# Scan stage of a two-layer conv and state-space kernel: the dt spreads of a tile issued ahead of its outer products on TensorE

## The chip, the cores and the metric

The kernel runs on one core of one Trainium2 chip. Its time is the device time of one execution in microseconds (us); the median of three runs is quoted. A profile is one further execution, recorded by the hardware profiler. Engines are named as the profile names them: PE is TensorE (PEld its weight loads), DVE is VectorE, ACT is ScalarE, POOL is GpSimd, SP is the engine that issues the DMAs.

## What is computed

Layer 0 is a routed window attention with an MLP on an input of 8 x 56 x 56 x 256 values. Layer 1, where the change lies, is a selective scan over the 3,136 positions of each of 8 images, with 512 channels (Dn) and 64 states (N) per channel. Cut to its core:

```python
dt = softplus(dt_raw @ w_dt + dt_bias)
A = -exp(A_log)

def step(h, inp):
    xt, dtt, Bt, Ct = inp
    dA = exp(dtt[:, :, None] * A)
    h = dA * h + (dtt * xt)[:, :, None] * Bt[:, None, :]
    y = einsum('bdn,bn->bd', h, Ct)
    return (h, y)
```

After the scan come a skip term, a layernorm, a projection and the residual. All inputs and outputs are float32.

## The kernel before, in words

The program runs six phases one after the other: `phase_qkv`, `phase_route`, `phase_attention`, `phase_steps` (convolution, dt, B, C), `phase_scan` (L1393) and `phase_out`. Only `phase_scan` is touched.

**Tiling of the scan.** The 128 partitions hold 2 images x 64 states, and the 8 images make 4 pairs (`PAIRS_B`). Time is cut into 49 blocks of 64 tokens (`NTB`, `TB`), a block into 4 steps of 16 tokens (`NST`, `TS`), the channels into 16 groups of 32 (`NDG`, `GD`). A *unit* is one channel group in one block, so there are 49 x 16 = 784 units. A unit has 8 *tiles* (`NJ`), j = 0 to 7: step j // 2, and two of the four image pairs, by j % 2. In all that is 6,272 tiles. Tiles 2i and 2i + 1 are called a *pair of tiles* below.

**What a tile costs each engine.** The five engines run the same nest (`block_of_tokens`, then u, then j), each with its own instruction list written out by hand, and meet at semaphores:

- PE, `outer` (L1709): 8 bf16 matmuls form the term (dt x) B of the tile in PSUM bank j % 2 of `wB_ps` (L1723), after a wait until DVE has scanned the tile before last in that bank (`scanned`). Then 2 float32 matmuls (4 records in the trace) add the product `g0` of decay and carried state in the first column (L1729), and `wB_ready` tells DVE.
- PE, `spread` (L1734): 2 bf16 matmuls of 512 columns spread the dt of 4 channels of the **next** unit over the state partitions (L1741), one into each of the two banks of `dt_ps`. Each waits until ACT has used the spread before last (`dA_ready`, as its bank is the same). The 16 spreads (`FILLS`) for the next unit go with the 8 tiles of this one, two per tile (`FPJ`).
- PE, `contract` (L1744): with each odd tile 32 records of float32 matmuls contract the states of an earlier pair of tiles with C (L1755).
- ACT, `decay` (L1786): four exponentials per tile (two per spread) turn the spreads into `dA` of the next unit (L1794). `dA` has two buffers, by the unit's parity. Before the first exponential for a unit ACT therefore waits, in the same instruction, for `scanned` to say that every tile of the unit that last used the buffer is done:

```python
for f in range(first, last):
    act.wait_ge(dt_spread, FILLS * unit + f + 1)
    if f == 0:
        wait(act, scanned, NJ * (unit - 1))
```

  `unit` is the next unit here, so the wait is for all tiles ahead of the current unit. At even tiles ACT then copies a contraction out of PSUM (`take_fan`, L1805).
- POOL, `start_tile`: forms `g0` (L1594) and clears the first column of `dA` (L1596). For tile 0 of a unit it waits for all 16 spreads' exponentials of that unit (L1586). Between these it folds outputs.
- DVE, `scan` (L1688): one scan instruction over 128 x 1024 elements per tile. It waits for `wB_ready` and for POOL's clearing.
- SP issues the loads of `x_diag` (released when PE has ended the last tile of the previous unit), of `dt_rows` (released when the spreads of a unit are all issued and done), and the stores of y.

**Order around the change.** On PE a tile's work stands as `outer`, `spread`, and at odd tiles `contract`. The blocks run in a hardware loop of two blocks per turn.

Of the kernel before, what the change touches and what calls it, by code (L numbers as in the profile page):

```python
# [63 lines left out]
def wait(eng, semaphore, value):  # L64

    if not isinstance(value, int) or value > 0:
        eng.wait_ge(semaphore, value)
# [1325 lines left out]
def phase_scan(nc, a, DTR, XR, BR, CTR, Y):  # L1393
    with ExitStack() as ctx:
# [75 lines left out]
        def run(eng, block_of_tokens):  # L1470

            block_of_tokens(0, 0, True)
            with eng.Fori(0, (NTB - 3) // 2) as i:
                block_of_tokens(2 * i + 1, 1, True)
                block_of_tokens(2 * i + 2, 0, True)
            block_of_tokens(NTB - 2, 1, True)
            block_of_tokens(NTB - 1, 0, False)
# [222 lines left out]
        @block.tensor  # L1700
        def _(pe):
            pe.wait_ge(s_ready, NREADY)
            pe.wait_ge(a_capped, 2)
            for t in range(DT):
                last = nc.tensor.transpose(fan_ps[:, 0, t * P:(t + 1) * P],
                                           A_log[:, t, :, :].rearrange("p h n -> p (h n)"), ident[:, :])
            last.then_inc(a_turned, 1)

            def outer(tb, v, u, j):  # L1709

                unit = NDG * tb + u
                K, st, half = NJ * unit + j, j // 2, j % 2
                if j == 0:
                    pe.wait_ge(x_loaded[u % 2], 16 * NTAU * (unit // 2 + 1) if isinstance(unit, int)
                               else 8 * NTAU * (unit - u % 2) + 16 * NTAU)
                    if u == 0:
                        pe.wait_ge(bc_loaded[v], 8 * NBC * (tb - v) + 16 * NBC)
                wait(pe, scanned, K - 1)
                for i in range(HP):
                    p = HP * half + i  # L1720
                    by_time = wB_ps[:, j % 2, i, :].rearrange("p (d t) -> p t d", t=TS)
                    for tg in range(NTG):
                        nc.tensor.matmul(by_time[:, NTAU * tg:NTAU * tg + NTAU, :],  # L1723
                                         b_rows[v][:, NTG * st + tg, p, :],
                                         x_diag[u % 2][:, :, NTG * st + tg, p, :],
                                         start=tg == 0, stop=False, skip_group_check=True)
                pe.wait_ge(g0_ready, K + 1)
                for i in range(HP):
                    last = nc.tensor.matmul(wB_ps[:, j % 2, i, :].rearrange("p (d t) -> p d t", t=TS)[:, :, 0],  # L1729
                                            ident[:, :], g0[:, j % RING, i, :], start=False, stop=True,  # L1730
                                            skip_group_check=True)
                last.then_inc(wB_ready, 1)

            def spread(unit, v, first, last):  # L1734

                if first == 0:
                    pe.wait_ge(dt_loaded[v], 8 * (unit - v) + 16)
                for f in range(first, last):
                    wait(pe, dA_ready, FILLS * unit + f - 1)
                    d = f * DPF % QD  # L1740
                    nc.tensor.matmul(dt_ps[:, f % 2, :, :], pick[:, f * DPF // QD, :],  # L1741
                                     dt_rows[v][:, d:d + DPF, :], start=True, stop=True).then_inc(dt_spread, 1)

            def contract(tb, v, u, st):  # L1744

                q = NST * (NDG * tb + u) + st
                pe.wait_ge(scanned, 2 * q + 2)
                wait(pe, fan_taken, q - 1)
                if isinstance(q, int) and q == 0:
                    pe.wait_ge(a_exp, 1)  # L1750
                if u == 0 and st == 0:
                    pe.wait_ge(c_ready, tb + 1)
                for x in range(NTG):
                    for p in range(PAIRS_B):
                        last = nc.tensor.matmul(  # L1755
                            fan_ps[32 * p:32 * p + 32, st % 2, 0:GD * NTAU],
                            c_cols[v][:, NST * p + st, x, :, :].rearrange("k h t -> k (h t)"),
                            hs[:, (2 * st + p // HP) % RING, p % HP, :, NTAU * x:NTAU * x + NTAU],
                            start=x == 0, stop=x == NTG - 1)
                last.then_inc(fanned, 1)  # L1760

            def block_of_tokens(tb, v, more):
                for u in range(NDG):
                    first = isinstance(tb, int) and tb == 0 and u == 0
                    for j in range(NJ):
                        outer(tb, v, u, j)
                        if u + 1 < NDG or more:
                            spread(NDG * tb + u + 1, (u + 1) % 2, FPJ * j, FPJ * j + FPJ)
                        if j % 2 and j >= 3:
                            contract(tb, v, u, (j - 3) // 2)  # L1770
                        elif j == 1 and u > 0:
                            contract(tb, v, u - 1, NST - 1)
                        elif j == 1 and not first:
                            contract(tb - 1, 1 - v, NDG - 1, NST - 1)

            spread(0, 0, 0, FILLS)
            run(pe, block_of_tokens)
            contract(NTB - 1, 0, NDG - 1, NST - 1)

# [362 lines left out]
```

## Time and profile before

| | us |
|---|---|
| median of three runs (26523.7 to 26542.58) | 26523.91 |
| the profiled execution's own time | 26546.99 |
| its span, first to last instruction | 26544.6 |
| phases ahead of the scan | about 9,700 |
| scan stage, first to last scan instruction | 9,704.8 to 24,724.3 |
| phase after it | about 1,800 |

| engine | busy us, whole span | share |
|---|---|---|
| PE | 23214.7 | 87% |
| PEld | 16814.3 | 63% |
| DVE | 19303.8 | 73% |
| ACT | 14201.3 | 53% |
| POOL | 8959.4 | 34% |

The mean granted TensorE clock over the span was 0.929 of full speed. Busy time of PE is from modelled ends of pipelined matmuls, so that a matmul's record can reach past the start of the next; where PE is followed below, it is by the starts of its instructions. The timeline merges neighbours of one kind on one engine into a row with their count, and gives in brackets the idle time ahead of the first and what ended it.

### The profile page before, as it was taken

To read this page: it belongs to the slowest core of one execution; us is meant where nothing else is said; L and a number is where in the kernel's file an instruction comes from. 1 tells how busy PE (TensorE), PEld (TensorE's weight loads), DVE (VectorE), ACT (ScalarE), POOL (GpSimd) and SP (SyncE) were. 2 spreads that over 40 slices of the span, in tenths; PEclk is the share of its full clock that TensorE was granted. 3 is DMA by queue.
4 is the path that set the end of the run, shared out by engine and by line. 5 is a ranking of instruction groups with operands and counts; after the bars stand their busy time and mean duration, and the time that the engine had idled before them with its cause. 6 is when DMAs were issued, how large, how long until landed. Compare 5 with 4: busy or idle time off the path is not lost. (4 is left out here: it accounts for less than half of the span.)

```text
span 26544.6 us, 666713 instructions
## 1 busy us (share of the span) xinstructions
PE 23214.7 (87%) x228292; PEld 16814.3 (63%) x228292; DVE 19303.8 (73%) x16762; ACT 14201.3 (53%) x35615; POOL 8959.4 (34%) x24623
## 2 busy tenths in 40 slices
PE   8777777777777779999999999999999999999766
PEld 5455555553333347777777777777777777777433
DVE  4566666663222249999999999999899999999422
ACT  3344444443333346666666666666666666666211
POOL 0000000001111135555555555555455555555211
PEclk9888888888888889999999999999999999999887
DMA  4322222223444531111111111111111111111222
GB/s 149 102 73 73 73 74 75 73 73 72 81 84 83 85 55 29 29 28 29 29 28 29 29 30 29 28 29 28 28 29 29 28 29 29 29 29 28 72 85 83
DMA packets 3475062, 1389.93 MB, mean 52 GB/s; under 512 B 2792505, under 2 KB 3293370, under 8 KB 3471563
## 3 DMA queue, kind: packets, MB, share of 16 engines
q1 hardware_dynamic: 3471563, 1345.32, 21.2%
q8 instruction: 1946, 31.88, 0.5%
q14 instruction: 1553, 12.72, 0.2%
HBM read 862.66 MB, written 482.15 MB: 51 GB/s over the span
## 5 line engine op out<-in xcount | busy, mean ns | idle before, releaser
L1688 DVE TENSOR_TENSOR_SCAN s_hs<-s_dA,s_wB_ps 128x1024 f32<-128x1024 f32 x6272 | 14002.4, 2274 | 1054.8 <-PE s_wB_ps L1729 1041.4
L1794 ACT ACTIVATE s_dA<-s_dt_ps,s_A_sb 128x256 f32<-128x256 f32 x25088 | 9846.5, 478 | 4900.9 <-PE s_dt_ps L1741 4895.0
L1723 PE MATMUL s_wB_ps<-s_x_diag,s_b_rows 72*128 72x128 bf16 x50176 | 6629.1, 313 | 126.7 <-issue 98.3
L1723 PEld LDWEIGHTS s_wB_ps<-s_x_diag,s_b_rows 72*128 72x128 bf16 x50176 | 5142.6, 130 | 1538.9 <-issue 753.5
L1741 PE MATMUL s_dt_ps<-s_dt_rows,s_pick 72*128 72x512 bf16 x12544 | 4289.0, 387 | 82.2 <-DMA s_dt_rows<-DTR 34.7
L1729 PE MATMUL s_wB_ps<-s_g,s_ident 128*128 128x32 f32 x25088 | 3670.2, 270 | 0.0
L1729 PEld LDWEIGHTS s_wB_ps<-s_g,s_ident 128*128 128x128 f32 x25088 | 3569.9, 203 | 130.3 <-POOL s_g L1594 129.7
L1755 PE MATMUL s_fan_ps<-s_hs,s_c_cols 128*32 128x128 f32 x100352 | 3438.5, 278 | 1.0 <-DVE s_hs L1688 1.0
L1755 PEld LDWEIGHTS s_fan_ps<-s_hs,s_c_cols 128*32 128x32 f32 x100352 | 2580.8, 110 | 747.5 <-issue 581.9
L1594 POOL TENSOR_TENSOR s_g<-s_dA,s_hs 128x64 f32<-128x64 f32 x4704 | 2032.9, 432 | 2183.9 <-DVE s_hs L1688 1498.6
L1610 POOL TENSOR_TENSOR s_own<-s_fan,s_mask 128x128 f32<-128x128 f32 x3136 | 1251.4, 399 | 3296.6 <-ACT s_fan L1805 3296.6
L1283 PE MATMUL p_cv_ps<-p_x_halo,p_conv_diag 128*128 128x440 f32 (+1 forms) x4032 | 1649.6, 574 | 715.0 <-DMA p_x_halo<-XI 692.7
L1741 PEld LDWEIGHTS s_dt_ps<-s_dt_rows,s_pick 72*128 72x128 bf16 x12544 | 1538.1, 140 | 994.2 <-ACT s_dA L1794 952.8
L1596 POOL TENSOR_TENSOR s_dA<-s_dA 128x64 f32<-128x64 f32 x6272 | 1887.6, 301 | 491.2
L1283 PEld LDWEIGHTS p_cv_ps<-p_x_halo,p_conv_diag 128*128 128x128 f32 x4032 | 820.9, 205 | 1549.2 <-issue 1353.1
L940 ACT ACTIVATE b_probs<-b_scores,b_neg_max 128x256 f32<-128x256 f32 x1568 | 720.7, 472 | 2016.6 <-DVE b_neg_max L697 2016.6
L685 DVE SCALAR_TENSOR_TENSOR b_lepe<-b_v_halo,b_lepe_k,b_lepe 128x432 f32<-128x432 f32 (+2 forms) x2688 | 1607.8, 668 | 0.0
L694 DVE TENSOR_REDUCE b_row_max<-b_scores 128x4 f32<-128x1024 f32 x392 | 478.9, 1222 | 985.2 <-PE b_scores L794 984.2
L794 PE MATMUL b_scores<-b_k_sel,b_q_blk 128*128 128x256 f32 x3136 | 926.2, 445 | 254.2 <-DMA b_k_sel<-KT 146.6
L659 POOL TENSOR_TENSOR b_rstd<-b_var_eps,b_half 112x4 f32<-112x4 f32 x56 | 57.0, 1017 | 3165.0 <-DVE b_var_eps L98 3165.0
L1210 POOL TENSOR_TENSOR p_dts<-p_dt_rest,p_dts 128x1792 bf16<-128x1792 f32 x56 | 200.8, 3585 | 2628.9 <-ACT p_dts L1372 2628.9
L858 PE MATMUL b_tail_ps<-b_w_sb,b_hid 128*112 128x256 f32 x3584 | 897.6, 408 | 98.4 <-ACT b_hid L967 98.4
(188 smaller groups left out, 21397.0 us busy)
## 6 DMA issues: line engine op xcount, KB each, us to landing
s_x_diag<-XR SPq DMA_DIRECT2D x3136, 72.0 KB
b_k_sel<-KT SPq DMA_DIRECT2D x1568, 64.0 KB, 1.8
b_v_sel<-VN SPq DMA_DIRECT2D x1568, 64.0 KB, 2.2
DTR<-p_dts SPq DMA_DIRECT2D x168, 448.0 KB, 4.6
s_dt_rows<-DTR SPq DMA_DIRECT2D x784, 96.0 KB
p_x_halo<-XI SPq DMA_DIRECT2D x56, 1120.0 KB, 8.4
XI<-b_xi SPq DMA_DIRECT2D x56, 896.0 KB, 4.0
XG<-p_xg SPq DMA_DIRECT2D x56, 896.0 KB, 8.1
```

Source lines behind the costliest of these rows:

```text
L685: step = nc.vector.scalar_tensor_tensor(grid, src, tap, grid, ALU.mult, ALU.add)
L794: last = nc.tensor.matmul(scores[:, j // 2, (j % 2) * NKEY:(j % 2 + 1) * NKEY], q_blk[u][:, i, j // 2, 2 * (j % 2):2 * (j % 2) + 2, :], k_ ...
L1283: step = nc.tensor.matmul(cv_ps[:, t % 2, :T].rearrange("p (h w) -> p h w", w=W)[:, :, lo:hi], conv_diag[:, CK * y + x, t, :], x_halo[b % ...
L1594: nc.gpsimd.tensor_tensor(g0[:, j % RING, :, :], head, state, ALU.mult).then_inc(g0_ready, 1)
L1596: nc.gpsimd.tensor_tensor(head, head, head, ALU.subtract).then_inc(dA_cut, 1)
L1610: nc.gpsimd.tensor_tensor(own[:, :, :], fan[st % 2][:, :, :], mask[:, :].rearrange("p (d t) -> p d t", d=1).broadcast_to([P, GD, NTAU]), A ...
L1688: nc.vector.tensor_tensor_scan(flat(hs[:, j % RING, :, :, :]), flat(dA[u % 2][:, st, HP * half:HP * half + HP, :, :]), wB_ps[:, j % 2, :, ...
L1723: nc.tensor.matmul(by_time[:, NTAU * tg:NTAU * tg + NTAU, :], b_rows[v][:, NTG * st + tg, p, :], x_diag[u % 2][:, :, NTG * st + tg, p, :], ...
L1729: last = nc.tensor.matmul(wB_ps[:, j % 2, i, :].rearrange("p (d t) -> p d t", t=TS)[:, :, 0], ident[:, :], g0[:, j % RING, i, :], start=Fa ...
L1741: nc.tensor.matmul(dt_ps[:, f % 2, :, :], pick[:, f * DPF // QD, :], dt_rows[v][:, d:d + DPF, :], start=True, stop=True).then_inc(dt_sprea ...
L1755: last = nc.tensor.matmul(fan_ps[32 * p:32 * p + 32, st % 2, 0:GD * NTAU], c_cols[v][:, NST * p + st, x, :, :].rearrange("k h t -> k (h t) ...
L1794: step = nc.scalar.activation(dA[u % 2][:, :, :, d, :].rearrange("n s p t -> n p s t"), dt_ps[:, f % 2, i, :].rearrange("n (p s t) -> n p ...
```

## The change

In PE's loop over tiles the two spreads of a tile stand ahead of its outer products instead of behind them. No instruction is added or removed, and the lists of the other four engines are the same.

```diff
                     for j in range(NJ):
-                        outer(tb, v, u, j)
                         if u + 1 < NDG or more:
                             spread(NDG * tb + u + 1, (u + 1) % 2, FPJ * j, FPJ * j + FPJ)
+                        outer(tb, v, u, j)
                         if j % 2 and j >= 3:
                             contract(tb, v, u, (j - 3) // 2)
```

The first place is on PE, inside the hardware loop, where one unit ends and the next begins: the last spreads and the contraction of tile 7, then tile 0. Before:

```order
L1741 MATMUL s_dt_ps<-s_dt_rows,s_pick 128x512 [waits s_dA_ready]
L1747 ISA
L1755 MATMUL s_fan_ps<-s_hs,s_c_cols 32x128 [waits s_fan_taken,s_scanned]
L1755 MATMUL s_fan_ps<-s_hs,s_c_cols 32x128 x15
L67 ISA [waits s_x_loaded1]
L1723 MATMUL s_wB_ps<-s_x_diag,s_b_rows 128x4x32 [waits s_scanned]
L1723 MATMUL s_wB_ps<-s_x_diag,s_b_rows 128x4x32 x7
L1727 REGISTER_ALU
L1729 MATMUL s_wB_ps<-s_g,s_ident 128x32 [waits s_g0_ready]
L1729 MATMUL s_wB_ps<-s_g,s_ident 128x32
L1737 ISA
L67 ISA [waits s_dt_loaded0]
```

With the change, the same place:

```order
L1755 MATMUL s_fan_ps<-s_hs,s_c_cols 32x128 [waits s_fan_taken,s_scanned]
L1755 MATMUL s_fan_ps<-s_hs,s_c_cols 32x128 x15
L1737 ISA
L67 ISA [waits s_dt_loaded0]
L1741 MATMUL s_dt_ps<-s_dt_rows,s_pick 128x512 [waits s_dA_ready] x2
L67 ISA [waits s_x_loaded1]
L1723 MATMUL s_wB_ps<-s_x_diag,s_b_rows 128x4x32 [waits s_scanned]
L1723 MATMUL s_wB_ps<-s_x_diag,s_b_rows 128x4x32 x7
L1727 REGISTER_ALU
L1729 MATMUL s_wB_ps<-s_g,s_ident 128x32 [waits s_g0_ready]
```

The spreads of tile 0 now stand in front of its outer products and of the wait for `x_diag`; those of tile 7 have moved ahead of the outer products of tile 7 and so no longer stand in front of the contraction.

The second place is what follows on PE with the change, tile 1, the first odd tile of the unit:

```order
L67 REGISTER_ALU
L1741 MATMUL s_dt_ps<-s_dt_rows,s_pick 128x512 [waits s_dA_ready]
L67 REGISTER_ALU
L1741 MATMUL s_dt_ps<-s_dt_rows,s_pick 128x512 [waits s_dA_ready]
L1723 MATMUL s_wB_ps<-s_x_diag,s_b_rows 128x4x32 [waits s_scanned]
L1723 MATMUL s_wB_ps<-s_x_diag,s_b_rows 128x4x32 x7
L1727 REGISTER_ALU
L1729 MATMUL s_wB_ps<-s_g,s_ident 128x32 [waits s_g0_ready]
L1729 MATMUL s_wB_ps<-s_g,s_ident 128x32
```

Moved here are the outer products of tile 1, which DVE needs: they now stand behind two spreads, each of which waits for an exponential of tile 0's spreads on ACT.

The third is ACT, whose list is the same before and after; it is shown for the waits of the first exponentials for a new unit:

```order
L1794 ACTIVATE s_dA<-s_dt_ps,s_A_sb 128x4x4x16 [waits s_scanned,s_dt_spread]
L1794 ACTIVATE s_dA<-s_dt_ps,s_A_sb 128x4x4x16
L1794 ACTIVATE s_dA<-s_dt_ps,s_A_sb 128x4x4x16 [waits s_dt_spread]
L1794 ACTIVATE s_dA<-s_dt_ps,s_A_sb 128x4x4x16
L1805 ACTIVATE s_fan<-s_fan_ps 128x128 [waits s_own_ready,s_fanned]
```

Nothing moved here; only what the first row waits for is reached at another time.

## Rows read from the trace of the kernel before

**Rows 1.** Windows by stage: bounds, length, busy us of each engine, granted clock, DMA, GB/s.
```profile
0.00:9700.00 9700.00, 7238.73 (x36113) 4454.13 (x36113) 4793.74 (x10042) 3771.77 (x6910) 983.62 (x660) 0.87 0.36 83
9700.00:24727.00 15027.00, 14841.18 (x188123) 11646.99 (x188127) 14002.44 (x6272) 10130.10 (x28200) 7752.54 (x23899) 0.98 0.12 29
```

**Rows 2.** Timeline of one regular pair of tiles: start, us, engine, line, operation, count, idle.
```profile
20005.39 0.60 PE L1741 MATMUL s_dt_ps<-s_dt_rows,s_pick 72*128 72x512 bf16 x2
...
20005.74 0.43 POOL L1594 TENSOR_TENSOR s_g<-s_dA,s_hs 128x64 f32<-128x64 f32 x1 [0.80 <-DVE s_hs L1688]
20005.75 4.46 DVE L1688 TENSOR_TENSOR_SCAN s_hs<-s_dA,s_wB_ps 128x1024 f32<-128x1024 f32 x2 [0.16 <-PE s_wB_ps L1729]
20005.81 1.57 ACT L1794 ACTIVATE s_dA<-s_dt_ps,s_A_sb 128x256 f32<-128x256 f32 x4 [1.38 <-PE s_dt_ps L1741]
20005.83 1.03 PE L1723 MATMUL s_wB_ps<-s_x_diag,s_b_rows 72*128 72x128 bf16 x8
...
20007.07 0.76 PE L1741 MATMUL s_dt_ps<-s_dt_rows,s_pick 72*128 72x512 bf16 x2
...
20007.43 0.10 PEld L1741 LDWEIGHTS s_dt_ps<-s_dt_rows,s_pick 72*128 72x128 bf16 x1 [0.29 <-ACT s_dA L1794]
20007.49 1.57 ACT L1794 ACTIVATE s_dA<-s_dt_ps,s_A_sb 128x256 f32<-128x256 f32 x4
...
20007.75 1.08 PE L1755 MATMUL s_fan_ps<-s_hs,s_c_cols 128*32 128x128 f32 x32
```

**Rows 3.** Timeline of the first tile of the next unit, same columns.
```profile
20008.77 1.05 PE L1723 MATMUL s_wB_ps<-s_x_diag,s_b_rows 72*128 72x128 bf16 x8
20009.31 0.34 POOL L1594 TENSOR_TENSOR s_g<-s_dA,s_carry 128x64 f32<-128x64 f32 x1 [1.29 <-ACT s_dA L1794]
...
20010.18 0.60 PE L1741 MATMUL s_dt_ps<-s_dt_rows,s_pick 72*128 72x512 bf16 x2
...
20010.54 4.47 DVE L1688 TENSOR_TENSOR_SCAN s_hs<-s_dA,s_wB_ps 128x1024 f32<-128x1024 f32 x2 [0.33 <-PE s_wB_ps L1729]
...
20010.68 1.57 ACT L1794 ACTIVATE s_dA<-s_dt_ps,s_A_sb 128x256 f32<-128x256 f32 x4 [1.63 <-PE s_dt_ps L1741]
```

**Rows 4.** Timeline of DVE: the scans up to the next unit's first.
```profile
20019.87 4.46 DVE L1688 TENSOR_TENSOR_SCAN s_hs<-s_dA,s_wB_ps 128x1024 f32<-128x1024 f32 x2 [0.17 <-PE s_wB_ps L1729]
20024.49 4.46 DVE L1688 TENSOR_TENSOR_SCAN s_hs<-s_dA,s_wB_ps 128x1024 f32<-128x1024 f32 x2 [0.16 <-PE s_wB_ps L1729]
20029.29 4.46 DVE L1688 TENSOR_TENSOR_SCAN s_hs<-s_dA,s_wB_ps 128x1024 f32<-128x1024 f32 x2 [0.33 <-PE s_wB_ps L1729]
```

**Rows 5.** What ended the idle time before ACT's exponentials (L1794): us, times.
```profile
  PE s_dt_ps L1741: 4895.0, 3183
  DVE s_hs L1688: 1.5, 1
```

**Rows 6.** Timeline of PE: one stall, columns as Rows 2.
```profile
10343.93 1.04 PE L1723 MATMUL s_wB_ps<-s_x_diag,s_b_rows 72*128 72x128 bf16 x8 [1.51 <-DMA s_x_diag<-XR]
```

**Rows 7.** Timeline of DVE around the same stall.
```profile
10334.71 4.46 DVE L1688 TENSOR_TENSOR_SCAN s_hs<-s_dA,s_wB_ps 128x1024 f32<-128x1024 f32 x2 [0.17 <-PE s_wB_ps L1729]
...
10353.36 2.29 DVE L1688 TENSOR_TENSOR_SCAN s_hs<-s_dA,s_wB_ps 128x1024 f32<-128x1024 f32 x1 [3.04 <-PE s_wB_ps L1729]
...
10361.23 4.46 DVE L1688 TENSOR_TENSOR_SCAN s_hs<-s_dA,s_wB_ps 128x1024 f32<-128x1024 f32 x2 [2.43 <-PE s_wB_ps L1729]
10365.86 2.29 DVE L1688 TENSOR_TENSOR_SCAN s_hs<-s_dA,s_wB_ps 128x1024 f32<-128x1024 f32 x1 [0.16 <-PE s_wB_ps L1729]
```

**Rows 8.** Windows of 30 us after a PE stall, columns as Rows 1: four of eleven.
```profile
10343.93:10373.93 30.00, 29.77 (x303) 23.17 (x303) 21.36 (x10) 16.23 (x45) 12.21 (x39) 0.77 0.13 33
...
20808.35:20838.35 30.00, 29.93 (x317) 23.80 (x318) 22.76 (x11) 16.47 (x46) 13.19 (x42) 0.83 0.13 35
23259.42:23289.42 30.00, 29.52 (x373) 23.40 (x374) 26.82 (x13) 19.35 (x54) 15.23 (x48) 1.00 0.12 35
23569.07:23599.07 30.00, 29.53 (x360) 23.33 (x360) 25.45 (x13) 18.92 (x54) 14.62 (x46) 0.94 0.12 33
```

## The prediction
> **What bounds the kernel now.** I read the windows by stage first. The scan stage takes 15,027 of 26,545 us, and in it DVE is busy for 14,002 us with 6,272 scans while PE is nominally busy for 14,841 [rows 1]. Two engines that full mean that the order of their meetings decides, so I went to the timeline of one pair of tiles and walked it by starts.
>
> A regular pair takes 4.62 us, of which DVE works 4.46 and idles 0.16 for PE's outer products [rows 2, 4]. Call the moment at which PE starts an even tile's spreads 0 (20005.39). ACT starts its four exponentials at 0.42 and ends at 1.99 (20005.81 + 1.57). PE meanwhile starts the odd tile's outer products at 0.44 and its first spread at 1.68, but the second spread's weight load waits 0.29 us for ACT and comes at 2.04. The contraction starts at 2.36, and the next even tile's outer products 1.02 later (20007.75 to 20008.77) [rows 2, 3]. Another 1.24 us of outer products, the span shown for the odd tile, brings PE to the next even spreads at 4.62. So the binding loop is even spreads, ACT's exponentials, second odd spread, contraction, outer products, and round again. DVE follows in its shadow: the even scan starts 0.36 us after PE has gone on to what stands behind the even outer products (20005.39 to 20005.75).
>
> At a unit's border a little more is lost. POOL forms the first tile's g0 late, because it waits for the last exponentials of that unit (1.29 us idle), so DVE idles 0.33 instead of 0.16 [rows 3]. A unit takes 18.75 us, from the scan at 20010.54 to that at 20029.29 [rows 3, 4]; that is 0.27 more than four pairs. 784 units make 14,700 us; the remaining 320 us of the stage are rarer stalls, which I keep as they are.
>
> **The change inside a unit: nothing.** The same instructions run. With the even spreads at 0, the even outer products start at 0.44, the odd spreads at 1.68, of which the second still waits for ACT until 2.04. Now the odd outer products start at 2.36, the contraction at 3.60, the next even spreads at 4.62. It is the same loop with its parts in another place. DVE's even scan starts at 1.68 + 0.36 = 2.04 and ends 2.23 later, at 4.27; the odd outer products, ready at 3.96, are in time. The odd scan ends at 6.50, the next even scan starts at 6.66: again 0.16 idle. POOL's g0 needs the scan before last, which starts POOL 0.16 us after its end [rows 2]; each g0 has over half a microsecond to spare, and the contraction of an odd tile needs a scan that ended 1.7 us before it. So I cost this at 0 us; its cover is ACT's loop of 4.62 against DVE's 4.46.
>
> **The change at a unit's border: a wait that was hidden comes out.** The spreads of tile 0 are the first for the next unit, and ACT may write that unit's decay only when tile 7 of the previous unit has been scanned, as both use one buffer. Today this costs nothing: tile 0's spreads start at 20010.18, the last scan ended at 20005.75 + 4.46 = 20010.21, and ACT started at 20010.68 [rows 2, 3]. In the whole trace DVE ended such a wait of ACT once, for 1.5 us [rows 5]. With the change PE issues these spreads ahead of tile 0's outer products, at 0, while the scan of tile 7 ends at 6.50 - 4.62 = 1.88. How long ACT takes to start after a scan's end no row shows. It is at least 0; the nearest row is POOL's start 0.16 us after a scan's end [rows 2], and PE to ACT takes 0.42 from a spread's start to its use, the upper bound. I take 0.16. ACT starts at 2.04 instead of 0.42, **1.62 us late** (1.46 with 0, 1.88 with 0.42, 125 us less or 204 more over the kernel).
>
> Who is late then? ACT ends at 3.61; the second spread of tile 1 comes at 3.66 instead of 2.04; and behind it, in PE's order, now stand tile 1's outer products, at 3.98 instead of 2.36. DVE, done with tile 0 at 4.27, waits for them until 5.58. The contraction comes at 5.22, tile 2's spreads at 6.24, and from there the loop of 4.62 has no slack in which to win it back. The late g0 at the border goes, with its 0.27 us, because the last spreads of the previous unit now reach ACT an outer product earlier against tile 0. A unit becomes 4 x 4.62 + 1.62 = **20.10 us, 1.35 more**, and 784 units cost 1,058 us.
>
> SP's queue: the load of x_diag is released by tile 7's outer products, which come 1.9 us later against the spreads, and the load of dt_rows stands behind it. Both have nearly a unit of 18.75 us until use, so I cost this at 0. The wait for x_diag no longer stands in front of tile 0's spreads; worth nothing beside the wait for the scan.
>
> **The clock, the larger term.** The wait leaves PE idle for about 1.3 us behind tile 0's outer products and 0.5 between the two spreads of tile 1, nearly all of it inside 2.1 us, once in every unit. The trace has such stalls already. At 10343.93 PE had idled 1.51 us for a DMA [rows 6], and in the 30 us after it the granted clock was 0.77 [rows 8]: 30 x 0.23 x 2 = 13.8 us at 1.2 GHz. I took all eleven stalls of the stage in which PE idled 1.3 to 2.5 us within 3 us. The clock in the 30 us behind them was 0.77 three times, 0.83 twice, 0.89 twice, 0.94 three times and 1.00 once, a mean of 0.87, or 7.8 us at the low level; four of them stand in [rows 8]. The three that were a single piece as compact as the new one (0.77, 0.83, 0.83) give 11.4 us. I take **9 us**, between them; bounds are 0 and 13.8.
>
> What that costs: from 10334.71 to 10365.86, five pairs and one border, DVE took 31.15 us [rows 7]; the same piece undisturbed takes 18.75 + 4.62 = 23.37 [rows 3, 4]. Of the 7.78 lost 1.51 are the stall, 6.27 the low clock: 0.45 us for each microsecond at it. So 9 x 0.45 = 4.05 us per unit.
>
> Sum: 1.35 + 4.05 = 5.40 us per unit, x 784 = 4,234 us; on the profiled execution's 26,547 us that makes **30,780 us**. The median of the runs is 26,524, 0.1% below that execution; it changes nothing. With 13.8 us low (7.56 per unit) it is 32,470, with 3.6 us (2.97 per unit) 28,880.
>
> The Trainium skill (TensorE: Matmul & The Clock Gate, section HAM oscillation — how this bites in real kernels) tells of a wait that returns with every tile and throttles TensorE again each time, but for waits longer than this one. By it alone the clock would hold here, and the sum would be that of the first rival. The rows differ: ten of eleven stalls of this size were followed by the low level, so I go by them.
>
> **Rivals.**
> - *The clock holds.* Only the 1.35 us remain: 27,605 us. For it speaks the one stall of eleven with 1.00 behind it [rows 8]; against it that the new stall comes 784 times and compactly. The skill's section above would have it so. 12%.
> - *PE stays low most of the time.* A pair at the low level took 7.87 us (10353.36 to 10361.23) [rows 7]; four make 31.5, 12.7 more per unit, 36,530 us in all. But after every stall in rows 8 the clock came back within 30 us, and at the low level PE is late anyhow, so that tile 7 is scanned before it asks. 4%.
> - *Faster.* If ACT's wait for tile 7 did not bite, the border would lose only its late g0: 0.27 x 784 = 212 us less, 26,335. The point where this decides is whether tile 7's scan ends before ACT gets tile 0's spreads, 0.42 after they start; by the sum it ends 1.46 later, and DVE, busy 4.46 of 4.62, cannot come earlier. 2%.
> - *No change*, both small effects cancelling: 2%. That PE's list does change is seen in the order of its instructions.
>
> **How the numbers follow.** The forecast has 80%, at 30,780 us, with its own range of 28,880 to 32,470. The range of 27,600 to 32,500 takes in the case where the clock holds. A measurement of this kernel can tell 0.2%, some 50 us, from no change. Faster 0.02, within 0.2% 0.02, slower 0.96.
>
> **What would show it.** ACT's exponentials (L1794) should have idled for DVE's scan (L1688) some 780 times by about 1.5 us. Once per unit DVE should wait about 1.3 us ahead of an odd scan, tile 1's. Regular pairs should still take 4.62 us, and POOL's g0 for tile 0 should no longer be late. The granted clock of the scan stage should fall from 0.98 to about 0.81 (9 of 24.15 us at half). If it stays at 0.98 and the stage grows by about 1,060 us, the clock step was wrong; if no wait of ACT for DVE appears, the whole is.

## The result

The changed kernel takes 33,739 us (median of 4 runs, 33,624 to 33,775) against 26,533 us for the kernel before: a ratio of 1.2707, 95% interval 1.2675 to 1.2739. It is slower by more than forecast: 30,780 us was predicted, with a range that ended at 32,500.

The profiled execution took 33,733 us, its span 33,730.5. A few executions are over 1.5% slower than the fastest of their kernel; medians and ratios below leave them out (one each of the second, fourth and seventh kernels), but the seventh's profile, 35,690 us against a median of 35,023, is of such an execution. The windows by stage, the columns as in [rows 1]:

```profile
0.00:9700.00 9700.00, 7265.58 (x36118) 4456.59 (x36119) 4793.11 (x10042) 3780.70 (x6920) 984.88 (x661) 0.87 0.36 83
9700.00:31936.00 22236.00, 21675.69 (x188123) 17451.99 (x188125) 14222.59 (x6272) 10270.81 (x28191) 7793.69 (x23898) 0.65 0.08 19
31936.00:33730.00 1794.00, 1124.85 (x4060) 709.18 (x4052) 507.62 (x448) 299.50 (x506) 223.30 (x64) 0.81 0.30 86
```

All of the loss is in the scan stage: 22,236 us instead of 15,027, with the same 6,272 scans. The granted clock fell from 0.98 to 0.65. The other two stages are as they were.

The timeline at a unit's border, while the clock was at 2.4 GHz (start, us, engine, line, operation, count, idle):

```profile
20065.36 0.60 PE L1741 MATMUL s_dt_ps<-s_dt_rows,s_pick 72*128 72x512 bf16 x2
20065.80 1.04 PE L1723 MATMUL s_wB_ps<-s_x_diag,s_b_rows 72*128 72x128 bf16 x8
...
20067.27 1.57 ACT L1794 ACTIVATE s_dA<-s_dt_ps,s_A_sb 128x256 f32<-128x256 f32 x4 [2.87 <-DVE s_hs L1688]
20067.41 2.29 DVE L1688 TENSOR_TENSOR_SCAN s_hs<-s_dA,s_wB_ps 128x1024 f32<-128x1024 f32 x1 [0.17 <-PE s_wB_ps L1729]
...
20068.16 0.39 PE L1741 MATMUL s_dt_ps<-s_dt_rows,s_pick 72*128 72x512 bf16 x1 [0.96 <-ACT s_dA L1794]
...
20068.89 0.39 PE L1741 MATMUL s_dt_ps<-s_dt_rows,s_pick 72*128 72x512 bf16 x1 [0.34 <-ACT s_dA L1794]
20069.12 1.04 PE L1723 MATMUL s_wB_ps<-s_x_diag,s_b_rows 72*128 72x128 bf16 x8
...
20070.62 2.29 DVE L1688 TENSOR_TENSOR_SCAN s_hs<-s_dA,s_wB_ps 128x1024 f32<-128x1024 f32 x1 [0.92 <-PE s_wB_ps L1729]
...
20085.34 0.61 PE L1741 MATMUL s_dt_ps<-s_dt_rows,s_pick 72*128 72x512 bf16 x2
```

This is the forecast border. PE issues tile 0's spreads at 20065.36; ACT starts 1.91 us later (2.04 forecast), released by DVE's scan; PE idles 0.96 us behind tile 0's outer products and 0.34 between the two spreads of tile 1 (1.3 and 0.5 forecast); tile 1's outer products start 3.76 us after the spreads (3.98 forecast), and DVE waits 0.92 us for them (1.31 forecast). The unit takes 19.98 us to 20085.34 (20.10 forecast). Compare [rows 3], where ACT waited for PE alone.

What was not forecast is the next view, windows of the same trace from 20,048 to 20,365 us:

```profile
20047.70:20088.60 40.90, 38.58 (x492) 31.22 (x490) 37.02 (x17) 26.77 (x75) 19.40 (x60) 1.00 0.10 27
20170.60:20351.40 180.80, 180.80 (x1293) 145.33 (x1286) 98.17 (x43) 70.03 (x191) 52.45 (x160) 0.50 0.07 18
20351.50:20365.00 13.50, 12.20 (x149) 10.06 (x149) 11.21 (x5) 9.07 (x26) 6.29 (x20) 1.00 0.09 25
```

Read the clock, third from the end: 1.00 for 41 us, then, after some short spells that are left out, 0.50 for 181 us and 1.00 again for 14. In the clock records of the stage there are 326 spells at 1.2 GHz, 15,749 us in all, and 104 of them last over 30 us; those hold 13,612 us. The kernel before had 36 spells and 502 us, 2 of them over 30 us, the longest 44. (The other of these 2 begins with the stage's last scan.)

Inside a long spell a unit looks different. One pair of tiles:

```profile
20204.04 1.94 PE L1755 MATMUL s_fan_ps<-s_hs,s_c_cols 128*32 128x128 f32 x32
...
20205.91 1.03 PE L1741 MATMUL s_dt_ps<-s_dt_rows,s_pick 72*128 72x512 bf16 x2
...
20206.73 1.92 PE L1723 MATMUL s_wB_ps<-s_x_diag,s_b_rows 72*128 72x128 bf16 x8
...
20209.15 1.04 PE L1741 MATMUL s_dt_ps<-s_dt_rows,s_pick 72*128 72x512 bf16 x2
...
20209.99 1.91 PE L1723 MATMUL s_wB_ps<-s_x_diag,s_b_rows 72*128 72x128 bf16 x8
...
20212.52 1.94 PE L1755 MATMUL s_fan_ps<-s_hs,s_c_cols 128*32 128x128 f32 x32
```

From contraction to contraction it is 8.48 us, PE does not wait for ACT, and its rows leave no idle time. PE alone sets the pace, and a unit inside a long spell takes 33.95 us, four such pairs. So ACT's wait for DVE is paid only at the high level:

```profile
  PE s_dt_ps L1741: 10889.9, 4767
  DVE s_hs L1688: 1075.8, 375
```

These are the two rows that answer to [rows 5]: 375 waits for the scan of 2.87 us each, which includes time that ACT would have waited for PE. The forecast sign was some 780 waits of about 1.5 us. All but one of the 375 ended while the clock was at 2.4 GHz.

### The profile page after: what moved, and what is told of

The parts are those of the page before. It is cut to its first block and busy times, and to the rows that moved or that the text cites. A ratio compares the mean times of both kernels' runs of the same rounds, so it can differ in the third digit from the quotient of the medians.

```text
span 33730.5 us, 666713 instructions
## 1 busy us (share of the span) xinstructions
PE 30066.1 (89%) x228292; PEld 22617.8 (67%) x228292; DVE 19523.3 (58%) x16762; ACT 14351.0 (43%) x35615; POOL 9001.9 (27%) x24623
## 5 line engine op out<-in xcount | busy, mean ns | idle before, releaser
L1688 DVE TENSOR_TENSOR_SCAN s_hs<-s_dA,s_wB_ps 128x1024 f32<-128x1024 f32 x6272 | 14222.6, 2282 | 8046.3 <-PE s_wB_ps L1729 7925.2
L1794 ACT ACTIVATE s_dA<-s_dt_ps,s_A_sb 128x256 f32<-128x256 f32 x25088 | 9856.7, 477 | 11965.7 <-PE s_dt_ps L1741 10889.9
L1723 PEld LDWEIGHTS s_wB_ps<-s_x_diag,s_b_rows 72*128 72x128 bf16 x50176 | 8002.0, 177 | 2513.6 <-issue 2054.3
L1723 PE MATMUL s_wB_ps<-s_x_diag,s_b_rows 72*128 72x128 bf16 x50176 | 9681.9, 415 | 2.0 <-DVE s_hs L1688 2.0
L1741 PE MATMUL s_dt_ps<-s_dt_rows,s_pick 72*128 72x512 bf16 x12544 | 5591.8, 526 | 581.0 <-ACT s_dA L1794 485.8
L1729 PEld LDWEIGHTS s_wB_ps<-s_g,s_ident 128*128 128x128 f32 x25088 | 5294.1, 288 | 0.0
L1755 PE MATMUL s_fan_ps<-s_hs,s_c_cols 128*32 128x128 f32 x100352 | 5066.0, 367 | 1.4 <-DVE s_hs L1688 1.4
L1729 PE MATMUL s_wB_ps<-s_g,s_ident 128*128 128x32 f32 x25088 | 5040.2, 334 | 0.0
L1755 PEld LDWEIGHTS s_fan_ps<-s_hs,s_c_cols 128*32 128x32 f32 x100352 | 3679.7, 146 | 348.6 <-DVE s_hs L1688 1.9
L794 PEld LDWEIGHTS b_scores<-b_k_sel,b_q_blk 128*128 128x128 f32 x3136 | 672.5, 221 | 435.7 <-issue 324.9
L1805 ACT ACTIVATE s_fan<-s_fan_ps 128x128 f32<-128x128 f32 x3136 | 922.4, 294 | 22.1 <-PE s_fan_ps L1755 22.1
```

The source lines that it names most:

```text
L794: last = nc.tensor.matmul(scores[:, j // 2, (j % 2) * NKEY:(j % 2 + 1) * NKEY], q_blk[u][:, i, j // 2, 2 * (j % 2):2 * (j % 2) + 2, :], k_ ...
L1688: nc.vector.tensor_tensor_scan(flat(hs[:, j % RING, :, :, :]), flat(dA[u % 2][:, st, HP * half:HP * half + HP, :, :]), wB_ps[:, j % 2, :, ...
L1755: last = nc.tensor.matmul(fan_ps[32 * p:32 * p + 32, st % 2, 0:GD * NTAU], c_cols[v][:, NST * p + st, x, :, :].rearrange("k h t -> k (h t) ...
L1794: step = nc.scalar.activation(dA[u % 2][:, :, :, d, :].rearrange("n s p t -> n p s t"), dt_ps[:, f % 2, i, :].rearrange("n (p s t) -> n p ...
```

## The experiments

Four theories, with what each says:
- A: what costs at the border is that tile 1's outer products stand behind spreads that wait for ACT. B: any early issue of tile 0's spreads costs it.
- C: the order of regular pairs (tiles 2 to 7) makes the low level last. D: the wait alone does it, whatever the order.

In the diffs `ahead` says which tiles have their spreads in front of their outer products; with False for all it is the kernel before, with True for all the change. "Low time" and "spells" are sums and counts of the clock records at 1.2 GHz that begin between the first and the last scan of the profiled execution.

| kernel | median us | ratio to before (95%) | stage us | low us | spells, over 30 us | longest us |
|---|---|---|---|---|---|---|
| before | 26,533 | | 15,020 | 502 | 36, 2 | 44 |
| the change | 33,739 | 1.2707 (1.2675 to 1.2739) | 22,230 | 15,749 | 326, 104 | 294 |
| 1: tile 0 ahead | 26,748 | 1.0074 (1.0040 to 1.0108) | 15,212 | 788 | 56, 0 | 27 |
| 2: from tile 2 | 27,037 | 1.0163 (1.0131 to 1.0196) | 15,546 | 1,464 | 43, 10 | 222 |
| 3: old order, wait | 30,478 | 1.1484 (1.1439 to 1.1528) | 18,997 | 7,229 | 488, 33 | 55 |
| 4: change, filled | 27,947 | 1.0531 (1.0480 to 1.0583) | 16,366 | 1,297 | 40, 18 | 85 |
| 5: tile 1 ahead | 30,802 | 1.1587 (1.1565 to 1.1608) | 19,358 | 7,973 | 702, 28 | 55 |
| 6: spreads apart | 26,520 | 0.9993 (0.9969 to 1.0016) | 15,052 | 1,321 | 54, 12 | 106 |
| 7: from tile 2, wait | 35,023 | 1.3181 (1.3156 to 1.3205) | 24,174 | 19,770 | 261, 250 | 215 |
| 8: change, 384 columns | 30,435 | 1.1487 (1.1449 to 1.1524) | 18,734 | 6,038 | 319, 65 | 79 |
| 9: apart, 128 columns | 26,643 | 0.9988 (0.9969 to 1.0007) | 15,027 | 1,004 | 51, 6 | 96 |
| 10: apart, 384 columns | 26,588 | 0.9961 (0.9944 to 0.9978) | 15,115 | 724 | 35, 4 | 61 |
| 11: change, 128 columns | 35,465 | 1.3309 (1.3267 to 1.3351) | 23,981 | 19,442 | 311, 119 | 283 |
| 12: even ahead, wait | 30,632 | 1.1561 (1.1542 to 1.1581) | 19,097 | 6,086 | 752, 0 | 24 |

Ratios are to runs of the kernel before on the same chip, whose median moved between 26,500 and 26,691 us from chip to chip; kernels that ran on different chips are compared by their ratios. The stage, low time and spells are of one execution each.

### Which move does the harm at the border

```diff
+                        ahead = j == 0
+                        if ahead and (u + 1 < NDG or more):
+                            spread(NDG * tb + u + 1, (u + 1) % 2, FPJ * j, FPJ * j + FPJ)
                         outer(tb, v, u, j)
+                        if not ahead and (u + 1 < NDG or more):
+                            spread(NDG * tb + u + 1, (u + 1) % 2, FPJ * j, FPJ * j + FPJ)
```

> Only tile 0's spreads stand ahead of the outer products; tiles 1 to 7 are as before. Theory A (the border wait does its harm because tile 1's outer products stand behind tile 1's spreads): ACT still waits for the scan of tile 7, but tile 1's outer products no longer stand behind that wait, the unit stays near 18.8 us, the clock near 0.98, 26,400 to 26,700 us. Theory B (any early issue of tile 0's spreads costs the 1.3 us of PE idle time and with it the clock): 30,000 us or more.

Measured: 26,748 us, 0.7% slower, just above theory A's range and far from B's. ACT waited for the scan here too, 726 times, but PE's matmuls idled for ACT only once, 0.3 us. Part of the 0.7% is the load of `dt_rows`, for which PE waited 83 us in all, against 13 before. Tile 0's spreads may be early; they cost little as long as tile 1's outer products are not behind the next ones. Theory B is out. The fifth kernel is the counterpart, `ahead = j == 1`:

> Only tile 1's spreads stand ahead of its outer products; tile 0 and tiles 2 to 7 are in the old order. Theory A (what does harm at the border is that tile 1's outer products stand behind tile 1's spreads, which wait for ACT, which waits for tile 7's scan): by the starts of the pair a unit takes 19.7 us at full clock with PE idle 0.9 and 0.5 us, and the low spells are those of the old order, 8 to 10 us per unit: 29,500 to 31,500 us. Theory B (early spreads of tile 0 are the harm): no loss, 26,400 to 26,800 us.

Measured: 30,802 us, in A's range, with 7,973 us low, but not by the way that the expectation gives. PE at the border:

```profile
20007.01 0.39 PE L1741 MATMUL s_dt_ps<-s_dt_rows,s_pick 72*128 72x512 bf16 x1 [0.80 <-ACT s_dA L1797]
...
20007.74 0.39 PE L1741 MATMUL s_dt_ps<-s_dt_rows,s_pick 72*128 72x512 bf16 x1 [0.34 <-ACT s_dA L1797]
```

ACT waited for a scan once in this whole trace. Tile 0's spreads stand right ahead of tile 1's here, four in a row, and ACT's own pace holds the later ones back. A unit without low clock takes 20.00 us (19.7 expected). So the fifth kernel shows that a hold-up of tile 1's outer products costs the time and the clock, whatever makes it; that in the change it is the scan which holds ACT is shown by the change's own timeline above.

The second kernel leaves the border in the old order, `ahead = j >= 2`:

> Tiles 0 and 1 are in the old order, tiles 2 to 7 in the new one. Theory A (all harm comes from the border): no long wait of PE, the unit takes about 18.8 us, the clock stays near 0.98, 26,400 to 26,700 us. Theory C (the new order itself, in regular pairs, makes TensorE fall or stay at the low level): most of the loss stays, above 30,000 us.

Measured: 27,037 us, 1.6% slower, outside both ranges. With the border's wait gone most of the loss is gone, and a unit without low clock takes 18.74 us, as before the change. But its 43 low spells, hardly more than the 36 of the kernel before, last longer: ten are over 30 us, one 222. A further one, of 287 us, began before the first scan and reaches 167 us into the stage. That was the first sign for C.

### Is the idle time of PE what lowers the clock

The fourth kernel is the change with work of no use in PE's idle time:

```diff
                         outer(tb, v, u, j)
+                        if j == 0:
+                            keep_busy(8)
...
+            def keep_busy(n):
+                for i in range(n):
+                    nc.tensor.matmul(fan_ps[:, 1, GD * NTAU:512], pick[:, 0, :],
+                                     pick[:, 0:3, :].rearrange("k q n -> k (q n)"), start=True, stop=True,
+                                     skip_group_check=True)
```

> The change, and between tile 0's outer products and tile 1's spreads eight more bf16 matmuls of 384 columns (about 1.3 us at full clock), whose results nobody reads. They fill the place in which PE idles for ACT. If the low clock comes from that idle time, PE stays at 2.4 GHz although it does more work: clock of the stage above 0.93, 27,400 to 27,900 us, the 1.23 us per unit of the wait alone. If it comes from anything else in the new order, 33,000 us or more.

Measured: 27,947 us, 47 above the range, and 5,792 faster than the change although it runs 6,272 matmuls more. The stage's window:

```profile
9700.00:26067.00 16367.00, 16105.83 (x194360) 12708.76 (x194363) 14089.61 (x6272) 10137.09 (x28186) 7721.73 (x23892) 0.96 0.11 26
```

The clock is back at 0.96. The median unit takes 19.99 us, the wait's own price at the full clock. That speaks for PE's idle time at the border as what the low clock hangs on. By itself it does not prove it, since the fill adds work as well as it takes idle time away; the third kernel, next, changes the idle time alone.

### Wait or order

The third kernel has the old order and one wait more, so that PE idles about as long once per unit, in one piece:

```diff
-                wait(pe, scanned, K - 1)
+                wait(pe, scanned, K if j == 0 else K - 1)
```

> The old order, with one wait added: tile 0's outer products wait for the scan of tile 7 of the previous unit. By the starts of the pair PE then idles 1.5 us in one piece per unit and a unit takes 19.98 us at full clock, as long as with the change. Theory D (a wait of this size once per unit is enough for the low clock, whatever the order): granted clock of the scan stage 0.6 to 0.75 and 31,000 to 35,000 us. Theory C (the new order is needed too): low spells of 3 to 14 us each as in the kernel before, 27,500 to 31,500 us.

Measured: 30,478 us. PE at the border and the window of the stage:

```profile
20034.00 1.03 PE L1723 MATMUL s_wB_ps<-s_x_diag,s_b_rows 72*128 72x128 bf16 x8 [1.53 <-DVE s_hs L1688]
```

```profile
9700.00:28702.00 19002.00, 17810.28 (x188102) 14022.40 (x188105) 14080.33 (x6272) 10190.18 (x28196) 7716.25 (x23896) 0.81 0.09 23
```

The wait is the forecast one, 1.53 us. The low time is 7,229 us over 784 units, 9.2 us each, where the prediction took 9, and the clock of 0.81 is the one it named. So the wait alone costs clock, but D is too strong and C's range holds: the same wait, but less than half of the change's low time. C's sentence on spells of 3 to 14 us misses: 180 of the 488 are longer, up to 55 us. The seventh kernel is the direct test, with this same wait and `ahead = j >= 2`. It differs from the third only in the order of tiles 2 to 7.

> Tiles 0 and 1 in the old order, 2 to 7 in the new one, and the wait of the third experiment (tile 0's outer products wait for tile 7's scan). It differs from the third experiment by the order of the regular pairs alone. Theory C (the new order of regular pairs makes the low level last longer): low share near that of the change, 0.6 or more of the stage, above 32,500 us. Theory D (only the wait matters, and the change's loss came from where it sits): like the third experiment, 30,000 to 31,000 us.

```profile
9700.00:33884.00 24184.00, 23319.95 (x188106) 18563.46 (x188109) 14240.64 (x6272) 10334.13 (x28212) 7775.05 (x23896) 0.59 0.07 18
```

Measured: 35,023 us, a clock of 0.59 in the stage, and 250 of 261 low spells over 30 us. In its four other executions the mean clock over the whole kernel was 0.694 to 0.696, against 0.822 to 0.830 for the third. C holds: the order of the regular pairs, which costs nothing at 2.4 GHz (second kernel), decides how long PE stays at 1.2 GHz. It is not that a pair is slower there: with either order it takes 8.49 us from one even scan to the next (median of pairs inside spells, third and seventh kernel).

### What in the order does it

The old order has an odd tile's spreads right in front of the contraction, the new one an even tile's right behind it. The eighth kernel adds one matmul in front of each contraction:

```diff
+                nc.tensor.matmul(fan_ps[:, st % 2, GD * NTAU:512], pick[:, 0, :],
+                                 pick[:, 0:3, :].rearrange("k q n -> k (q n)"), start=True, stop=True,
+                                 skip_group_check=True)
                 for x in range(NTG):
                     for p in range(PAIRS_B):
```

> The change, with one more bf16 matmul of 384 columns ahead of each contraction, nobody reads its result: 3,136 more matmuls, 0.16 us each at full clock, 500 us more of PE. Theory C1 (the low spells of 130 us hang on the exact course of a pair at the low level, 8.48 us long with PE's dense and sparse stretches in fixed places): they become short, and the kernel is faster than the change although it does more, 30,500 to 32,500 us. Theory C2 (they do not hang on it): 0.5 to 1 thousand us slower than the change, 34,200 to 34,800 us.

Measured: 30,435 us, 9.6% less than the change by the ratios, with 3,136 matmuls more. The spells did become shorter, none over 79 us though 65 are over 30, and the gain is a little larger than C1's range. The eleventh has 128 columns instead of 384:

> The change with one more matmul of 128 columns ahead of each contraction, a third of the eighth experiment's dose. A pair at the low level grows from 8.48 to about 8.6 us. Theory C1: the low spells of 130 us vanish or shorten, low share between the change's 0.71 and the eighth's 0.32, 29,500 to 33,000 us. If a gain needs the density of 384 columns and not merely another course of the pair, it stays within 1% of the change, 33,400 to 34,200 us.

Measured: 35,465 us, 5% **slower** than the change; the longest spell is 283 us and the low time rose to 19,442 us. Both sentences miss. It is not enough that a pair takes another course, and a third of the dose does not give a third of the gain.

The twelfth kernel has spreads on both sides of the contraction, and the wait of the third, `ahead = j >= 2 and j % 2 == 0`:

> As the third and seventh experiments (the same wait of tile 0's outer products), but only tiles 2, 4 and 6 have their spreads ahead; odd tiles keep them behind. The contraction of a pair then has spreads on both sides: the old order has them in front of it, the new one behind it. A regular pair at full clock should take about 4.8 us, as the odd outer products stand right behind the even ones. If spreads behind the contraction are what makes the low spells last, low spells of over 70 us appear and the low share is above 0.6, as in the seventh. If it is their absence in front of it, the spells stay below 35 us as in the third and the low share is 0.25 to 0.45, 30,000 to 31,500 us.

Measured: 30,632 us, low share 0.32, no spell over 24 us. Spreads behind the contraction do no harm when there are also spreads in front of it. That fits "absence in front"; but its regular pair is also longer at the full clock (4.76 us) and PE's wait at the border is longer (2.0 us), so it is one more case and not a proof. (The third kernel's spells reach 55 us, not the 35 that the expectation gives it.)

### A version without either wait

The sixth kernel uses what the timeline showed. One spread goes ahead of the outer products and one behind, so that PE should not wait for ACT; tiles 0 and 1 keep their outer products free of the border's wait.

```diff
+                        if feeds and j >= 2:
+                            spread(unit, w, f, f + 1)
                         outer(tb, v, u, j)
+                        if feeds and j < 2:
+                            spread(unit, w, f, f + 1)
+                        if feeds and j != 1:
+                            spread(unit, w, f + 1, f + 2)
...
+                        if feeds and j == 1:
+                            spread(unit, w, f + 1, f + 2)
```

Here `unit`, `w` and `f` are the next unit, its buffer and the tile's first spread; the last two lines stand behind the contraction.

> From tile 2 on the first spread stands ahead of the outer products and the second behind them; tile 0 has both behind, tile 1 has the first behind its outer products and the second behind the contraction. No spread then waits for ACT inside a pair and no outer product stands behind the border wait: PE needs 4.36 us per pair, DVE 4.46, so DVE becomes the bound. A regular pair falls from 4.62 to about 4.47 us, the stage by 400 to 700 us: 25,850 to 26,150 us if the clock stays near 0.98. If the many short idle times of PE now cost the clock, it is slower than the kernel before.

```profile
20000.36 13.28 DVE L1688 TENSOR_TENSOR_SCAN s_hs<-s_dA,s_wB_ps 128x1024 f32<-128x1024 f32 x6 [0.17 <-PE s_wB_ps L1729]
20013.96 4.47 DVE L1688 TENSOR_TENSOR_SCAN s_hs<-s_dA,s_wB_ps 128x1024 f32<-128x1024 f32 x2 [0.31 <-PE s_wB_ps L1729]
20018.59 13.28 DVE L1688 TENSOR_TENSOR_SCAN s_hs<-s_dA,s_wB_ps 128x1024 f32<-128x1024 f32 x6 [0.17 <-PE s_wB_ps L1729]
```

Measured: 26,520 us, no difference, 0.9993 (0.9969 to 1.0016), where some 2% less was expected. Yet the schedule works: DVE now runs six scans without a pause, and a unit takes 18.23 us (20000.36 to 20018.59) instead of 18.75, which is 0.52 x 784 = 408 us. The low time rose from 502 to 1,321 us, and 819 x 0.45 = 369 us took it back. That is no chance of one execution: over its twelve the mean clock of the whole kernel was 0.907 to 0.920, against 0.926 to 0.930 for the kernel before. The ninth and tenth put one matmul of 128 or 384 columns ahead of each contraction.

> The sixth experiment with one more bf16 matmul of 128 columns (0.05 us at full clock) ahead of each contraction, result unread. PE has about 0.1 us per pair to spare there, so a unit at full clock stays at 18.23 us. Theory C1 (long low spells hang on the exact course of a pair at the low level): the low time falls from 1,321 us towards the 500 us of the kernel before, 26,100 to 26,350 us, faster than the kernel before. Theory C2: unchanged, 26,450 to 26,650 us.

> The same with 384 columns, 0.16 us at full clock: PE then needs 4.52 us per pair against DVE's 4.46, some 0.1 us per pair or 300 us in all more than the sixth at full clock. Theory C1: low time near 500 us, 26,300 to 26,600 us. Theory C2: 26,750 to 27,000 us.

Measured: 26,643 and 26,588 us, ratios 0.9988 (0.9969 to 1.0007) and 0.9961 (0.9944 to 0.9978). On that chip the kernel before stood at 26,691 us, so the ratios count. The ninth shows no difference from the kernel before that can be told. Its unit without low clock takes 18.40 us where 18.23 was expected, and C1's time is missed. The tenth ends inside C1's range and is the one version of the study that beats the kernel before, by 0.4%.

The low times of 1,004 and 724 us are smaller than the sixth's 1,321, but each is of one execution, and the ninth's was the second fastest of twelve. The median of the mean clock over all executions is 0.915 for the ninth and 0.927 for the tenth, against 0.924 for the kernel before on that chip; the sixth had 0.916 against 0.929. So a clear gain of clock is shown for 384 columns and not for 128. The tenth's unit takes 18.71 us without low clock, hardly less than the 18.74 of the kernel before: its 0.4% comes mostly from the clock and not from the schedule.

## Why the prediction went wrong

- **What bounds the kernel, and the regular pair: right at 2.4 GHz.** There it takes 4.63 us, with DVE still idle for 0.16:

```profile
20058.14 4.46 DVE L1688 TENSOR_TENSOR_SCAN s_hs<-s_dA,s_wB_ps 128x1024 f32<-128x1024 f32 x2 [0.17 <-PE s_wB_ps L1729]
...
20062.77 4.46 DVE L1688 TENSOR_TENSOR_SCAN s_hs<-s_dA,s_wB_ps 128x1024 f32<-128x1024 f32 x2 [0.16 <-PE s_wB_ps L1729]
```

- **The border's wait: right at 2.4 GHz, slightly too large.** 1.23 us per unit at the full clock instead of 1.35. The fourth kernel shows its whole price, 19.99 us per unit. It was wrong, though, to charge it to all 784 units: in units at 1.2 GHz ACT does not wait for the scan, and only 375 waits are left.
- **The late g0 at the border: gone as said,** within these 1.23.
- **That the wait costs the clock: right.** The third kernel, which adds nothing but a wait, shows it, and the fourth fits. The Trainium skill (TensorE: Matmul & The Clock Gate, section HAM oscillation — how this bites in real kernels) tells of this for longer waits; the runs show it for PE idle times of 1.5 us that return every 20 to 30 us.
- **0.45 us lost per microsecond at the low level: right.** From the pairs it is 1 - 4.62 / 8.48 = 0.455. Of the stage's 7,210 us of growth, (15,749 - 502) x 0.455 = 6,937 are the clock, and 375 borders at 1.23 us are 461; together 2.6% more than measured.
- **How long the low level lasts: the term that failed.** 9 us per unit were taken, with 13.8 as the bound; it was 15,749 / 784 = 20.1. The eleven stalls from which the 9 us came all happened in the old order, and for the old order they were right: the third kernel measured 9.2. The step "the change inside a unit: nothing" was priced at 2.4 GHz alone, and then a duration measured with the old order was carried over to the new one. At 1.2 GHz the order of the regular pairs is not neutral.
- **The rival "PE stays low most of the time" was the nearest to the truth** and had 4%. The text put against it that the clock had come back within 30 us after every stall in [rows 8], which again was a fact of the old order, and of those eleven stalls: the same trace has a spell of 44 us at 18603, begun in an idle time of PE of 4.16 us that was too long to be among them. Its argument that at the low level tile 7 is scanned in time is correct, and is why a unit there costs 33.95 us without any wait. Its price of 31.5 per unit was low, since the pair it was read from ended in a recovered clock: 7.87 instead of 8.48.

**Left open.** Why a regular pair in the new order stays at 1.2 GHz for up to 294 us with PE never idle is not settled. Shown are the order's effect (third against seventh), a partial remedy of 384 columns and the failure of 128. The lengths give a hint: 200 of the seventh's 261 spells last 75 us, and 55 of the change's 104 long ones 130 us. Equal lengths speak for a beat with the regular course of the pairs and against chance, but no run shows what the beat is between. Taking ACT's wait away by a third decay buffer was not tried.

## What to carry to other kernels

Before moving work earlier on an in-order engine, follow the buffer that its consumer writes: here the spreads came early, their consumer could not, and what stood behind them on the engine paid. Price every order at both levels of TensorE's clock: the same wait of tile 0's outer products cost 5.0 us per unit in all in one order and 10.8 in the other (third and seventh kernels). How long a low spell lasts was read from the kernel before, and here it held only for instructions in that order.

## What had not been expected of the hardware

- PE stayed at 1.2 GHz for 181 us although its rows show no pause (180.80 us busy of 180.80 in the window above).
- 6,272 matmuls whose result nobody reads made the kernel 17% faster (fourth kernel against the change), 3,136 of them 10% faster (eighth), and 3,136 smaller ones 5% slower (eleventh).
- In the kernel with the spreads apart a schedule that is 2.8% shorter per unit at the full clock gave no time back, because the low time grew from 502 to 1,321 us.
